# A decoder layer with routed experts: the last sequence's projection split in two and its routing moved ahead of expert tiles

## The diff under test

The first eight heads' part of the last sequence's projection (the first of two 128-wide halves of the sum) is made in the last body, at units 33 to 36, and VectorE adds it in place to the embedding rows. In `end` only the second half is left, and the residual adds it to that sum. The expert tiles' own places move: the tiles' results go round three PSUM banks instead of two, fewer tiles stand between the steps of the last sequence's chain on TensorE, ScalarE and VectorE, the first halves of the norm go between the two residuals, the transposes of the normalised rows wait row by row, and GpSimd issues the four routes behind scatter 10 instead of scatter 13. The routes of the sequence before are issued one unit earlier. Core of the diff:

```diff
-    XB, YB = (0, 1), (2, 3)
+    XB, YB = (0, 1), (2, 3, 4)
+        ROUTED_AFTER = 11
...
 (GpSimd, body)
-                        if 28 <= t < 28 + T and last:
-                            route(b, t - 28)
+                        if 27 <= t < 27 + T and last:
+                            route(b, t - 27)
 (GpSimd, end)
-                for n in range(14):
+                for n in range(ROUTED_AFTER):
                     scatter(n)
                 for i in range(T):
                     route(s, i)
-                for n in range(14, NT):
+                for n in range(ROUTED_AFTER, NT):
                     scatter(n)
 (ScalarE, body)
+                    if t == 33 and last:
+                        attn_T(s.plus(1), 0)
 (ScalarE, end)
                 tile_T(0)
                 out_T(s, G - 1)
-                for n in range(1, 4):
-                    tile_T(n)
-                attn_T(e, 0)
+                tile_T(1)
+                tile_T(2)
                 attn_T(e, 1)
-                for n in range(4, 11):
+                for n in range(3, 9):
                     tile_T(n)
                 x2_T(e, 0)
                 x2_T(e, 1)
-                for n in range(11, NT):
+                for n in range(9, NT):
                     tile_T(n)
 (VectorE)
+            def add_first_heads(s, half):
+                e = emb[s.home][:, 2 * half:2 * half + 2, :]
+                dve.wait_ge(wo_first.sem, half + 1)
+                nc.vector.tensor_tensor(e, e, ps[:, XB[half], :].rearrange("p (i d) -> p i d", i=2),
+                                        ALU.add).then_inc(emb_sum.sem, 1)
...
+                    if t in (37, 38) and last:
+                        add_first_heads(s, t - 37)
...
             def end(s):
                 e = s.plus(1)
-                tile_sum(0)
                 divide(s, G - 1, misc(5))
-                tile_sums(1, 4)
+                tile_sums(0, 2)
+                dve.wait_ge(emb_sum.sem, 2)
+                dve.sem_inc(waited.sem, 1)
                 residual(e, 0)
+                back_norm(s, 0)
+                back_norm(s, 1)
                 residual(e, 1)
-                for piece in range(11):
+                for piece in range(2, 11):
                     back_norm(s, piece)
-                    if 5 <= piece < 9:
-                        tile_sum(piece - 1)
-                tile_sums(8, 12)
+                    if piece in (5, 7, 8):
+                        tile_sum({5: 2, 7: 3, 8: 4}[piece])
+                tile_sums(5, 9)
                 choose(e)
-                tile_sums(12, 13)
+                tile_sums(9, ROUTED_AFTER)
                 positions(e)
+                tile_sum(ROUTED_AFTER)
                 later_tile_counts()
-                tile_sums(13, 15)
+                tile_sums(ROUTED_AFTER + 1, ROUTED_AFTER + 3)
                 later_tile_rows()
-                tile_sums(15, NT)
+                tile_sums(ROUTED_AFTER + 3, NT)
 (TensorE)
-            def turn_rows(src, bank, c, done):
+            def turn_rows(src, bank, c, done, rdy=None):
                 for i in range(T):
+                    if rdy:
+                        pe.wait_ge(rdy[0].sem, rdy[0].at(rdy[1], i + 1))
...
+            def first_heads(tile, bank):
+                mm = pe.matmul(ps[:, bank, tile % 2 * D:(tile % 2 + 1) * D], bT[:, 0, tile * P:(tile + 1) * P],
+                               wo[:, 0, :], start=True, stop=True)
+                if tile % 2:
+                    mm.then_inc(wo_first.sem, 1)
...
+            def last_heads(tile, bank):
+                mm = pe.matmul(ps[:, bank, tile % 2 * D:(tile % 2 + 1) * D], bT[:, 1, tile * P:(tile + 1) * P],
+                               wo[:, 1, :], start=True, stop=True)
+                if tile % 2:
+                    mm.then_inc(wo_ps.sem, 1)
...
+                    if t == 33 and last:
+                        pe.wait_ge(at_rdy.sem, at_rdy.at(s, 2))
+                        pe.wait_ge(r_step.sem, r_step.at(s, 0))
+                        turn_rows(attn, misc(6), 0, aT_ps)
+                    if t in (35, 36) and last:
+                        pe.wait_ge(aT_rdy.sem, aT_rdy.at(s, 1))
+                        pe.wait_ge(s1_max.sem, s1_max.at(s, A1))
+                        first_heads(2 * t - 70, XB[t - 35])
+                        first_heads(2 * t - 69, XB[t - 35])
...
 (turn_tile, expert_tile)
                 if n < 2:
-                    pe.wait_ge(s1_max.sem, s1_max.at(Seq(B - 1), A1))
+                    pe.wait_ge(emb_sum.sem, n + 1)
...
-                if n > 1:
-                    pe.wait_ge(y_rdy.sem, n - 1)
+                if n > 2:
+                    pe.wait_ge(y_rdy.sem, n - 2)
...
 (TensorE, end)
                 turn_tile(0)
                 pv(s, G - 1, 2)
                 pv(s, G - 1, 3)
-                expert_tiles(0, 1)
+                turn_tile(1)
                 pe.wait_ge(at_rdy.sem, at_rdy.at(s, 3))
                 turn_out(s, G - 1, misc(5))
-                expert_tiles(1, 3)
+                expert_tile(0)
+                turn_tile(2)
                 pe.wait_ge(at_rdy.sem, at_rdy.at(s, G))
-                pe.wait_ge(r_step.sem, r_step.at(s, 0))
-                turn_rows(attn, misc(6), 0, aT_ps)
                 turn_rows(attn, misc(7), 1, aT_ps)
-                expert_tiles(3, 4)
+                expert_tile(1)
                 pe.wait_ge(aT_rdy.sem, aT_rdy.at(s, C))
                 for tile in range(T):
-                    tokens_by(bT, wo, misc(10 + tile // 2), tile, wo_ps)
-                expert_tiles(4, 10)
-                pe.wait_ge(xn2_rdy.sem, xn2_rdy.at(s, T))
+                    last_heads(tile, misc(10 + tile // 2))
+                expert_tile(2)
+                turn_tile(3)
+                expert_tiles(3, 8)
                 for c in range(C):
-                    turn_rows(xn2, misc(16 + c), c, x2_ps)
-                expert_tiles(10, 11)
+                    turn_rows(xn2, misc(16 + c), c, x2_ps, (xn2_rdy, s))
+                expert_tiles(8, 9)
                 gates(e)
-                expert_tiles(11, 13)
+                expert_tiles(9, ROUTED_AFTER)
                 ranks(e)
-                expert_tiles(13, NA)
+                expert_tiles(ROUTED_AFTER, NA)
```

More of the change, by code:

```diff
@@ L229, in tower @@
         wo_ps = signal("proj_in_psum", 2)
+        wo_first = signal("first_heads_in_psum", 0)
+        emb_sum = signal("first_heads_added", 0)
         h2_rdy = signal("h2_ready", 2, 1)
@@ L978, in tile_sum @@
                 dve.wait_ge(y_ps.sem, n + 1)
-                nc.vector.tensor_tensor(y[n % RT], ps[:, YB[n % 2], 0:D], y[n % RT], ALU.add)\
+                nc.vector.tensor_tensor(y[n % RT], ps[:, YB[n % 3], 0:D], y[n % RT], ALU.add)\
                     .then_inc(y_rdy.sem, 1)
@@ L1326, in expert_tile @@
                 pe.wait_ge(xi_rdy.sem, n + 1)
-                if n > 1:
-                    pe.wait_ge(y_rdy.sem, n - 1)
+                if n > 2:
+                    pe.wait_ge(y_rdy.sem, n - 2)
+                if n == 0:
+                    pe.wait_ge(s1_max.sem, s1_max.at(Seq(B - 1), A1))
                 if n == 1:
@@ L1331, in expert_tile @@
                 for c in range(C):
-                    mm = pe.matmul(ps[:, YB[n % 2], 0:D], xinT[:, n % 2, c, :],
+                    mm = pe.matmul(ps[:, YB[n % 3], 0:D], xinT[:, n % 2, c, :],
                                    we[:, c, bass.ds(e, 1), :].rearrange("p a d -> p (a d)"),
```

## The program it belongs to

```python
h = onehot(x) @ weight                                  # a row of the table per token
q, k, v = split(layernorm(h) @ W_qkv.T)                 # 16 heads, rotary positions on q and k
attn = softmax(where(causal, q @ k.T / 4, -inf)) @ v
h = h + attn @ W_o.T
n = layernorm(h)
chosen = argmax(n @ gate_w.T)                           # one of 8 experts
h = h + n + n @ expert_w[chosen].T
```

## Baseline

| | before |
|---|---|
| time, median of 3 (range) | 622.37 us (620.74 to 625.95) |
| the profiled execution: time, span | 616.68 us, 615.0 us |
| busy PE / DVE / ACT / POOL | 86% / 71% / 47% / 53% |
| mean granted TensorE clock | 0.944 |
| chain that ended last | PE 71%, DVE 15%, DMA 4%, issue 4% |

### Its profile

How to read it: one execution, slowest core, us unless ns; L and a number is a source line. 1 busy time by engine, 2 the same in 40 slices (tenths; PEclk the granted TensorE clock), 3 DMA queues, 4 the chain that set the end, 5 groups by cost and what they waited for, 6 DMA issues and landing times.

```text
span 615.0 us, 11969 instructions
## 1 busy us (share of the span) xinstructions
PE 528.6 (86%) x3680; PEld 297.3 (48%) x3680; DVE 439.2 (71%) x1172; ACT 290.2 (47%) x553; POOL 328.2 (53%) x534
## 2 busy tenths in 40 slices
PE   0637989798999899899989998999899989997692
PEld 0323435345554564456445644664565543575461
DVE  3486787679977997789779977896788776255131
ACT  0030475356646554646475547464746544522120
POOL 4500487357647655854586468326833424355573
PEclk9987989899999999989999999999999986899697
DMA  5034233013321332133123312221222661665880
GB/s 132 18 99 151 110 82 98 26 26 86 86 92 37 92 87 76 48 84 87 71 54 83 85 70 70 64 80 69 73 77 76 126 88 62 188 174 183 241 271 9
DMA packets 47900, 57.33 MB, mean 93 GB/s; under 512 B 8785, under 2 KB 38640, under 8 KB 47704
## 3 DMA queue, kind: packets, MB, share of 16 engines
q1 hardware_dynamic: 40238, 41.08, 25.3%
q0 software_dynamic: 6016, 14.05, 6.2%
q10 hardware_dynamic: 1584, 1.44, 0.8%
HBM read 18.76 MB, written 16.07 MB: 57 GB/s over the span
## 4 chain that ended last, share of the span: by engine, by line
PE 71%; DVE 15%; DMA 4%; issue 4%; ACT 1%; SPq 1%; POOL 1%; ACTq 1%; POOLq 0%; DVEq 0%
PE ps L1106 13%; PE ps L1087 11%; PE ps L1069 10%; PE ps L1026 9%; PE ps L1034 9%; DVE negm L726 4%; PE ps L1017 4%; PE ps L1332 3%; PE ps L1072 3%; PE ps L1049 2%; PE ps L1116 2%; DVE mparts L736 2%; DVE qk L719 1%; SPq L286 1%; PE ps L1321 1%
## 5 line engine op out<-in xcount | busy, mean ns | idle before, releaser
L726 DVE TENSOR_REDUCE negm<-ps 128x1 f32<-128x384 f32 (+3 forms) x352 | 218.6, 635 | 71.6 <-PE ps L1072 66.6
L558 ACT ACTIVATE probs<-ps 128x512 f32<-128x512 f32 (+1 forms) x352 | 191.8, 558 | 158.8 <-PE ps L1087 133.6
L430 POOL TENSOR_SCALAR_AFFINE_SELECT probs<-probs 128x128 f32<-128x128 f32 (+2 forms) x352 | 120.0, 348 | 218.6 <-ACT probs L558 216.0
L1069 PE MATMUL ps<-ks,qs 96*128 96x384 bf16 (+3 forms) x512 | 135.3, 310 | 3.0 <-DVE negm L726 2.9
L1087 PE MATMUL ps<-qs,ks 99*128 99x256 bf16 (+3 forms) x512 | 132.6, 312 | 1.9 <-ACT probs L558 1.7
L1106 PE MATMUL ps<-probs,vbuf 128*32 128x512 f32 (+3 forms) x1024 | 100.5, 466 | 0.6 <-POOL probs L430 0.5
L1072 PE MATMUL ps<-causal,idb 128*128 128x128 bf16 x384 | 83.3, 225 | 0.0
L1087 PEld LDWEIGHTS ps<-qs,ks 99*128 99x128 bf16 x512 | 47.8, 101 | 71.5 <-issue 33.2
L1026 PE MATMUL ps<-xnT,wqk 128*128 128x512 f32 x128 | 69.6, 636 | 3.0 <-DVE qk L719 2.3
L1069 PEld LDWEIGHTS ps<-ks,qs 96*128 96x128 bf16 x512 | 48.0, 99 | 43.5 <-DVE negm L726 18.1
L514 ACT ACTIVATE xnT<-ps 128x256 f32<-128x256 f32 (+1 forms) x56 | 24.9, 445 | 81.1 <-PE ps L1321 50.2
(11 more groups left out here) (100 smaller groups left out, 658.2 us busy)
## 6 DMA issues: line engine op xcount, KB each, us to landing
qs<-parts SPq DMA_DIRECT2D x186, 64.0 KB
ks<-parts SPq DMA_DIRECT2D x176, 64.0 KB
qs<-routed_rows SPq DMA_DIRECT2D x20, 258.0 KB, 3.4
ks<-routed_rows SPq DMA_DIRECT2D x20, 258.0 KB, 3.3
routed_rows<-pad SPq DMA_DIRECT2D x9, 258.0 KB, 6.7
we<-in_w_exp SPq DMA_DIRECT2D x1, 2048.0 KB, 9.1
ks<-parts ACTq DMA_DIRECT2D x16, 64.0 KB
wqk<-in_w_qk SPq DMA_DIRECT2D x1, 512.0 KB, 3.6
```

The costliest lines, as they stand in the source:

```text
L430: nc.gpsimd.affine_select(out=v, in_=v, compare_op=ALU.is_ge, fill=zero, base=0, pattern=[[0, U2[k][2]], [1, P]], channel_multiplier=-1).t ...
L558: nc.scalar.activation(probs[:, n % RING, 0:w], ps[:, S2B + n % 2, 0:w], ACT.Exp, scale=HEAD_DIM ** -0.5).then_inc(exped.sem, 1)
L726: nc.vector.tensor_reduce(negm[:, g % 2, h0:h0 + n, i], ps[:, S1B + at % 3, 0:n * (i + 1) * P].rearrange("p (h w) -> p h w", h=n), AX.X, A ...
L1069: mm = pe.matmul(ps[:, bank, x_ * w:(x_ + 1) * w], q[0:TROWS, hd, i * P:(i + 1) * P], kk[0:TROWS, hd, 0:w], start=i > 0, stop=i == 0 and x ...
```

## Expected

The tail was taken as bound by the last sequence's serial routing chain and GpSimd's 1.28 us per indirect transfer; 9 us gained, some returned by ring reuse, taken as 8: 622.4 - 8 = 614.4 us, range 610.0 to 618.5.

## On the chip

New time over old: 0.9884, so faster.

The changed kernel took 613.6 us (median of 4, 609.97 to 616.03), before 623.18 (median of 4). The ratio on record is 0.9884, 95% interval 0.9836 to 0.9933: 1.2% faster. The bare quotient of these two medians of four is 0.985. The profiled execution has a span of 608.2 us against 615.0, a mean granted clock of 0.951 against 0.944, and nearly the same busy times (TensorE 525.6 us against 528.6, GpSimd 328.0 against 328.2). So the work did not shrink. It was put in another order.

What follows compares the result with a forecast made beforehand.

Steps and rivals of the forecast that it cites:

- The forecast chain: Tail: positions at about 554 instead of 558.06, first route about 554.5 instead of 562.30, routes landed 562, tile 20 about 566.
- what leaves the chain: Tail: 2.2 us of TensorE, second residual some 4.3 us earlier against the body's end; with less work after it, 5.7 us.
- the body's price: Last body: four transposes and four projection matmuls add about 2.2 us on TensorE, delaying it 1.7 us after small waits filled.
- GpSimd's wait before scatter 20: GpSimd in the tail: scatters 11 to 19 run until 571, and the 4.29 us wait goes.
- The last 20 tiles: GpSimd from 571: 20 scatters at 1.28 us end at 597 instead of 606.16, 9 us; ring reuse gives some back.
- a turn of the ring: Buffer reuse in the tail: scatter 4.05 and reload 3.79 us, plus compute, close to ten scatters' 12.8; gives some gain back.
- The forecast way to the other side: Body's extra work stalls exponentials, scatters 11 to 19 hold back tiles 21 to 29; 3 us lost, 625 us; no own chance.

Runs made afterwards that it cites:

- A second comparison: The changed kernel as it is, run once more against the kernel before: 613.89 us (median of 12) against 621.3, ratio 0.9907 (0.9869 to 0.9946).

## Afterwards

### Why the prediction was right

Predicted were 614.4 us, 8 us less than before, and 613.6 were measured (623.18 before in the same comparison). A second comparison gave 613.9 against 621.3. By the ratio the gain is 7.2 us. By the profiles, counted from one mark that lies in the last body ahead of the change (the transpose of its last row maxima), it is 6.6 and 5.4 us. The main cause was the one that was forecast: in the tail GpSimd issues one indirect transfer every 1.28 us, and everything behind the last sequence's routed rows hangs on when they are issued. Their first issue moved from 562.30 to 554.22 us, the last scatter from 605.19 to 598.47, the end of the span from 615.0 to 608.2.

- **Where the 8.1 us of the routes come from.** Two things stood in the way: the positions, ready at 558.06, and GpSimd's queue, which kept the routes until 562.30. Of these 4.24 us some 2 were scatter 13's wait for its sum on VectorE, so it was the place behind scatter 13 and not the issue of three scatters alone that held the routes. The changed kernel has 1.48 us in their place: 5.32 and 2.76 make the 8.1. The changed order of tiles brought the positions 2.6 us nearer to the end of the last body (25.9 to 23.3 us with the projection whole in the tail) and the first heads' part another 2.1 (to 21.3). The rest of the 5.3 us by which the positions came earlier is a body 0.5 us shorter and 0.2 us that lie ahead of the change. With GpSimd's queue of before and all else changed, the routes stood 6 us behind finished positions, and the kernel took 618.0 us where the changed one took 613.9 (medians of twelve; the means differ by 2.3). With nothing changed but the three scatters put behind the routes, the routes left 0.9 us after the positions instead of 4.2, and the end came 3.2 us earlier from the mark (618.3 us against 624.2 by medians). The three scatters cost nothing there: GpSimd had waited 4.29 us for tile 20, and that wait fell to 0.47.
- **Each part alone has about half of the gain.** By the profiles, from the mark to the end: routes alone -3.2 us, chain alone (first heads in the body and the new order of tiles, with the routes behind scatter 13) -2.4 and -3.8, both -6.6 and -5.4; where two numbers are given there were two profiles. Together they give about the sum of the parts. Inside the chain only the split of the projection was taken back by itself; the third PSUM bank and the new orders of TensorE, ScalarE and VectorE were not run one by one.
- **What the projection's split adds is shown in the chain, not in the time.** With the projection whole in the tail and all else changed the positions came 2.1 us later after the body's end, the same in two profiles. The times were 617.1 against 613.9 us by medians of twelve, 2.0 us apart without the two slowest, too close for their spread of 7 to 11 us.
- **The forecast chain.** Positions were expected at about 554 and came at 552.7; the first route was expected half a microsecond behind them, at 554.5, and it came 1.5 us behind them, at 554.2, because scatter 10 stood in between; two errors cancel here. Four routes and their landing were expected at 562, and the last landed at 562.1; tile 20 in its buffer at 566, and it was turned at 565.8.
- **The terms that were mis-sized: what leaves the chain, and the body's price.** The positions were put 5.7 us nearer to the body's end, 4.3 of them by an earlier second residual, less 1.7 us for a longer body: 4.0 us. Against the body's end the residual started 2.9 us earlier (9.8 us after it before, 6.9 after the change), what follows it took 1.7 us less, and the positions came 4.6 us nearer. The body was not longer but 0.5 us shorter. These two errors went opposite ways and left 5.3 us against 4.0, so the near hit on the positions is in part luck.
- **Why the body was not longer.** 2.2 us of TensorE were expected. The added records took 2.97: the transposes 0.85 at the lower clock, twice the 0.44 of four like them in the tail, and the eight matmuls 2.12, against 1.82 for eight in the tail. Yet the body ended 0.5 us sooner, and the granted clock was 0.81 in 520 to 525 us instead of 0.50. In one pair of profiles whose clocks nearly agree stretch by stretch, in another course, the same work made the body 1.5 us longer. So the price is about 1.5 us there, and here the earlier return of the clock outweighed it. That return was seen in every profile with the long low stretch (four with the work, at 0.81 to 0.84 in the five microseconds where the two without it have 0.50). That the added matmuls bring it about is likely from this, but not shown, and why, no run shows.
- **GpSimd's wait before scatter 20 did not go.** It was expected to vanish, with scatters 11 to 19 running until 571; they did run until 570.6, and a wait of 1.93 us stayed. The step that failed is that tile 20 can be multiplied when it arrives. TensorE's order has the turn of tile 21 ahead of it, and tile 21 landed at 567.8, 2.0 us after the turn of tile 20 began. Then the multiplication itself ran at 1.2 GHz, 2.07 us instead of 1.03, after TensorE had waited 2.45 and 1.69 us. TensorE was expected to idle hardly at all. The Trainium skill, TensorE: Matmul & The Clock Gate, in its section "HAM oscillation — how this bites in real kernels", says that waits for transfers between bursts of matmuls bring the clock down and make the next burst start slow. The trace agrees: 2.07 and 1.85 us for tiles 20 and 21 at a granted clock of 0.50, then 1.03.
- **The last 20 tiles.** 20 scatters at 1.28 us from 571 were expected to end at 597, and they ended at 599.4: 1.5 us from the late scatter 20, the rest from steps longer than 1.28 us, where the second tile's slow start (0.8 us) and reloads into the ring held GpSimd up. With fills that stretched GpSimd's step from 1.28 to 1.47 us the stretch grew by 1.6 to 2.5 of the 3.6 us added. So GpSimd has only a little slack there, as was forecast: a turn of the ring is close to ten issues, and both limits share the tail. In the chain a scatter takes 4.24 us from issue to landing and the reload 3.95. The Trainium skill, DMA: Bandwidth & Descriptors, in its section "Anatomy of one DMA — SWDGE (gpsimd) path", gives a fixed 2.0 us plus the bytes, an estimate of 2.3 us for these 128 KB. The trace has 4.24, issue of 0.97 included and with other transfers under way (DMA share 0.89 from 570 to 590), and the measurement decides.
- **How much of the hit is luck.** The mechanism shows 5.4 to 6.7 us in the profiles, less than the 8 that were forecast; 1.5 us of the difference are the late scatter 20. Executions of one kernel lie up to 15 us apart, so that 613.6 fell within 1 us of 614.4 is luck; the interval allows a gain of 0.7 to 1.6%.

The forecast way to the other side, scatters behind the routes holding back tiles 21 to 29, did not happen: SyncE, which issues the loads, waited for no scatter's landing before 575 us, when the loads of tiles 20 to 29 were out; tile 21's load left at 564.35, one step of 1.27 us behind tile 20's.

### What to carry to other kernels

An engine that works through its queue in order at a fixed step is a critical resource even at 54% busy: count the slots in front of the transfer that others wait for, and put the ones nobody waits for behind it, into the wait that it would have anyway. Shortening a chain and moving its last step ahead in a queue are two separate gains. Here each alone brought some 3 us, and both together about the sum. Count also what the items ahead in the queue wait for: one of them waited here for a result that another engine makes behind the chain's last step. Where a software pipeline turns tile n + 1 before it multiplies tile n, the first tile after a gap pays for the second tile's load as well.

### What the runs showed of the hardware

The step of GpSimd's indirect transfers is 1.28 us (0.97 of issue, 0.30 of gap) in every profile here, where nothing holds it up and nothing stands between. A fill of 0.33 us between two of them lengthened the step by 0.19 only: the gap shrank to 0.16.

The scatter between executions goes with the granted clock: the 29 of the kernel before ran from 612.0 us at a mean clock of 0.952 to 627.6 at 0.927, with a correlation of -0.94 between time and clock. Part of it falls in the first 100 us (0.91 in one profile of the changed kernel, 0.86 in another, with the mark 4.5 us later), where nothing was changed. So medians of four executions did not rank kernels 3 us apart. Counting from a mark ahead of the change takes out what lies before it, but the clock in the body stays: two profiles of one kernel still ended up to 3.0 us apart. Pieces of the chain behind the body repeated within 0.12 us.

The first tile after TensorE's wait took 2.07 us at 1.2 GHz, the second 1.85, the third 1.03 at 2.4 GHz; in the kernel before 2.07, 1.91 and 1.03.
